# Shifting a unit's scan steps by two slots, and counting a pair of comparisons only once, in a two-layer recurrent kernel

## The chip, the core and the metric

The kernel runs on one core of a Trainium2 chip. The metric is the device time of one execution in microseconds. The engines are PE (TensorE, matrix products), DVE (VectorE), ACT (ScalarE), POOL (GpSimd) and SP (SyncE, which here only issues DMAs). Each engine works through its own queue in order; semaphores tie the queues together.

## What is computed

The input x is 4 sequences of 1024 tokens with 128 features. Two layers follow each other, each of the form x = x + s * silu(f):

```
xn = layernorm(x);  s = retention(xn)                 # layer 0
f = w3(gelu(h2(gelu(h1(silu(w1 xn) * (w2 xn))))))     # ternary weights
x = x + s * silu(f)

xn = layernorm(x)                                     # layer 1
u, gate = split(xn @ W_in + b_in)
xc = silu(causal_conv(u, 4 taps))
B, C = split(xc @ W_x + b_x)                          # 16 states
h[t] = a * h[t-1] + xc[t] * B[t]                      # for each feature and state
s = ((sum over states of C[t] * h[t] + D * xc[t]) * silu(gate)) @ W_out + b_out
score = xn @ w_router                                 # the 512 best of 1024 tokens
f = xn + [token is chosen] * sigmoid(score) * mlp(xn)
x = x + s * silu(f)
```

A token is chosen if fewer than 512 tokens of its sequence have a higher score, an equal score counting by the lower index. So each token's rank is a count of comparisons with all 1024 tokens.

## The kernel before

The work is cut into 8 units, each half a sequence (512 tokens); units 2b and 2b+1 are the halves of sequence b. Features or (state, feature) pairs lie on the 128 partitions and tokens along the free dimension.

The order is written out by hand. Periods p = -1 to 8 have 16 slots each, and every engine's `slot(p, s)` says what it issues in slot s. `units(p)` names what is in work: v = p+1 is in layer 0's products (`z1`, `z2`, `hidden("h1")`, `hidden("h2")`, `ffn_out`), w = p+2 is being normalised for it, n = p is in the first part of layer 1 (norm, convolution, gate, B, C, score), t = p-1 in ranking, the MLP's second product and the output of the scan, and e = p-2 in the output projection. An engine that is late in a slot holds up all that stands behind it in its own queue.

The scan of a unit has 16 steps, each 8 features x 16 states on the partitions. Step k of unit u runs through these:

- SP loads the features' rows of xc, repeated for the 16 states, from a copy in HBM (`spread_x`, L418), up to four steps ahead, into one of `NROWS` = 5 buffers.
- DVE multiplies them by B (`times_b`, L1336), for the first `BSTEPS` = 3 steps from SBUF (`Bt`), then from a copy in PSUM (`bbank`) that ACT makes (`keep_B`, L740); then it scans (`scan`, L1359). In even units it copies the last column for the next unit (L1363).
- POOL multiplies by C (`weigh_states`, L548).
- PE sums over the states, four steps at a time (`gather_y(u, quad)`, L1071), into `ybank`; the first also adds D * xc (L1066). DVE takes the sum (`gate_y`, L1368).

`scanned(p, s)` says which step a slot holds. `LEAD` is 8: unit p's step 0 is in slot 8 of period p and step 15 in slot 7 of period p+1.

POOL has besides: `low_hidden` (L510), the low parts of layer 0's hidden values (the products there are split into a high and a low part), in slots 1 to 4, 6 to 9 and 11 to 14, each ahead of that slot's `weigh_states`; `rstd_l0` in slot 8, on which ACT's normalisation of w hangs, `low_xn`, `scale_q`, `add_output`, `weigh_update`, `add_tokens` and `add_residual`.

`hidden(kind, v, m)` on PE (L932) gives one of four blocks of 128 hidden values. ACT takes it twice (L642, L643), and POOL makes its low part; `hidden("h2", v, 0)` (slot 10) needs the low parts of all four "h1" blocks. The last layer-0 product `ffn_out` (slot 15) needs the low parts of the "h2" blocks. ACT takes its result (`gate_l0`, L662, tile `sc`), and DVE's `residual_l0` (L1257) in slot 0 of the next period waits for that. PE writes layer 0's results and the MLP's first products (`mod_up`, L1045) alternately into two banks `bank0a`, and waits for ACT to have taken the last but one.

Ranking: DVE's `compare(u, pos)` (L1305) compares the scores of unit u's tokens with 128 tokens of its own half, in slots 11 to 14 of period u, and `compare_other(u)` (L1316) with the 512 of the other half at once, in slot 10 of period u+1 (slot 0 for the last unit). Each gives ones and zeros in `beats` (bf16). PE sums them over the partitions by a product with a matrix of ones (`rank`, L1039), in slots 7, 9 and 12, into `bank1d`, and DVE's `token_weights` (L1322, slot 12) compares the count with 512.

## Time and profile before

| | |
|---|---|
| median of 3 runs | 546.79 us (545.92 to 547.64) |
| the profiled execution | 545.56 us, its span 543.8 us |
| PE, DVE, POOL, ACT busy | 82%, 75%, 74%, 54% of the span |
| mean granted clock of PE | 0.95 of full speed |

The span runs from the first to the last instruction; 1.8 us of the execution lie outside it. A row of a timeline gives the start in us, the duration, engine, line, operation, tiles, count, and in brackets the idle time of the engine just before it with what ended that. Starts of successive rows can overlap the ends, since an engine begins the next instruction before the last one has drained.

### The profile page before, as it was taken

What the parts mean: (1) busy time and instruction counts of PE and PEld (TensorE: products, weight loads), DVE (VectorE), ACT (ScalarE), POOL (GpSimd) and SP (SyncE); (2) the same over time, 40 slices, a digit from 0 to 9 for tenths busy, and PEclk for the clock granted to TensorE, in tenths of its full rate; (3) what the DMA queues carried; (4) which work ended last, traced back from release to release, by engine and by line L of the source; (5) the groups of instructions that cost most, each with busy time, mean ns of one, the idle gap of its engine ahead of it and who ended that gap; (6) DMA issues with size and microseconds to landing.
All of it is one profiled execution on the core that took longest, in us unless ns stands there. A gap on an engine that the chain in (4) does not pass through costs nothing.

```text
span 543.8 us, 6040 instructions
## 1 busy us (share of the span) xinstructions
PE 443.4 (82%) x1777; PEld 259.0 (48%) x1791; DVE 407.9 (75%) x659; ACT 291.4 (54%) x475; POOL 404.7 (74%) x316
## 2 busy tenths in 40 slices
PE   0796978898889897989899888989798999485743
PEld 0575645644564455545565456445554464131211
DVE  2282144959788977989598959898789779958985
ACT  3664736774567545763676366745676447313300
POOL 1673543887599959985999769985999599855582
PEclk9997979899999999999999999999999999978865
DMA  8300006311513143221532162214321332215220
GB/s 316 136 20 4 1 0 175 85 51 40 155 60 86 50 125 108 77 77 47 152 96 78 37 176 77 79 39 118 115 79 58 96 99 78 78 44 165 85 74 19
DMA packets 25379, 46.97 MB, mean 86 GB/s; under 512 B 3072, under 2 KB 4096, under 8 KB 25088
## 3 DMA queue, kind: packets, MB, share of 16 engines
q1 hardware_dynamic: 24336, 45.13, 28.1%
q10 hardware_dynamic: 1008, 1.41, 0.8%
q8 instruction: 18, 0.29, 0.2%
q14 instruction: 17, 0.14, 0.1%
HBM read 42.33 MB, written 4.19 MB: 86 GB/s over the span
## 4 chain that ended last, share of the span: by engine, by line
POOL 35%; DVE 23%; issue 17%; PE 16%; ACT 5%; DMA 1%; SPq 0%; DVEq 0%; POOLq 0%; ACTq 0%
POOL hs L548 15%; DVE hs L1359 10%; PE bank0a L932 7%; DVE xbank L1336 7%; POOL hidAl L510 6%; POOL hidBl L510 5%; PE bank1a L1012 2%; POOL xnTl L492 2%; POOL g L526 2%; POOL g L522 2%; DMA Bt<-w_in 1%; POOL xr L530 1%; POOL q L499 1%; PE ybank L1071 1%; DVE st L1262 1%
## 5 line engine op out<-in xcount | busy, mean ns | idle before, releaser
L548 POOL TENSOR_TENSOR hs<-hs,Ct 128x512 f32<-128x512 f32 x127 | 184.6, 1459 | 32.6 <-DVE hs L1359 19.7
L510 POOL TENSOR_TENSOR hidAl<-plain,hidAh 128x512 fp32r<-128x512 f32 x48 | 64.6, 1346 | 37.7 <-ACT hidAh L643 31.3
L1359 DVE TENSOR_TENSOR_SCAN hs<-decay,carry,xbank 128x512 f32<-128x512 f32 x63 | 80.5, 1278 | 7.6
L510 POOL TENSOR_TENSOR hidBl<-plain,hidBh 128x512 fp32r<-128x512 f32 x48 | 66.1, 1378 | 26.6 <-ACT hidBh L643 18.7
L1359 DVE TENSOR_TENSOR_SCAN hs<-decay,xbank 128x512 f32<-128x512 f32 x64 | 78.0, 1219 | 5.6 <-DVE xbank L1336 0.5
L1336 DVE TENSOR_TENSOR xbank<-xs,bbank 128x512 f32<-128x512 f32 x104 | 71.4, 687 | 1.3
L642 ACT ACTIVATE plain<-bank0a,col 128x512 f32<-128x512 f32 x64 | 44.2, 690 | 45.2 <-PE bank0a L932 44.0
L932 PE MATMUL bank0a<-hidBh,hTh 128*128 128x512 f32 x128 | 57.7, 451 | 1.7 <-ACT q L675 1.7
L932 PE MATMUL bank0a<-hidAh,hTh 128*128 128x512 f32 x128 | 57.0, 445 | 1.7 <-ACT q L675 1.7
L932 PE MATMUL bank0a<-hidAl,hTh 128*128 128x512 f32 x128 | 51.6, 403 | 0.0
L932 PE MATMUL bank0a<-hidBl,hTh 128*128 128x512 f32 x128 | 50.7, 396 | 0.0
L1071 PE MATMUL ybank<-hs,gat 128*32 128x512 f32 x254 | 36.8, 646 | 16.2 <-POOL hs L548 16.2
L1336 DVE TENSOR_TENSOR xbank<-xs,Bt 128x512 f32<-128x512 f32 x24 | 27.3, 1136 | 25.3 <-ACT Bt L630 22.6
L1012 PE MATMUL bank1a<-ynT,w_conv 128*128 128x512 f32 (+3 forms) x64 | 36.1, 673 | 0.0
L1305 DVE SCALAR_TENSOR_TENSOR beats<-srow,scol,earlier 128x512 bf16<-128x512 f32 x32 | 34.9, 1089 | 0.0
L750 ACT ACTIVATE fh<-bank0a,col 128x512 f32<-128x512 f32 x32 | 21.3, 687 | 24.3 <-PE bank0a L1045 24.2
L1045 PE MATMUL bank0a<-ynT,lw 128*128 128x512 f32 x64 | 33.8, 634 | 0.0
L630 ACT ACTIVATE xc<-bank1a,b_conv 128x512 f32<-128x512 f32 x8 | 5.5, 687 | 45.9 <-PE bank1a L1012 45.9
L932 PEld LDWEIGHTS bank0a<-hidAh,hTh 128*128 128x128 f32 x128 | 24.7, 193 | 10.8 <-ACT q L675 2.5
L932 PEld LDWEIGHTS bank0a<-hidBh,hTh 128*128 128x128 f32 x128 | 24.2, 189 | 11.3 <-issue 3.1
L1257 DVE TENSOR_TENSOR sc<-bank0d,sc 128x512 f32<-128x512 f32 x8 | 5.5, 692 | 31.1 <-ACT sc L662 31.1
L1054 PE MATMUL bank1d<-fh,w2l 128*128 128x512 f32 x56 | 28.5, 594 | 0.0
(184 smaller groups left out, 951.7 us busy)
## 6 DMA issues: line engine op xcount, KB each, us to landing
xs<-x_rows SPq DMA_DIRECT2D x128, 256.0 KB, 3.4
xt<-x_tok SPq DMA_DIRECT2D x8, 256.0 KB, 4.5
xr<-x_feat SPq DMA_DIRECT2D x8, 256.0 KB, 7.6
x_rows<-xc SPq DMA_DIRECT2D x8, 256.0 KB, 2.0
out<-xr SPq DMA_DIRECT2D x7, 256.0 KB, 2.2
fh<-h_w SPq DMA_DIRECT2D x1, 1024.0 KB, 10.0
hs<-h_w SPq DMA_DIRECT2D x1, 1024.0 KB, 11.9
lw<-l_w ACTq DMA_DIRECT2D x1, 640.0 KB, 5.4
```

The source lines that it names most:

```text
L510: pool.tensor_tensor(low[:, m, :], plain[:, k % NPLAIN, :], high[:, m, :].bitcast(F32), ALU.subtract).then_inc(hidden_low, 1)
L548: pool.tensor_tensor(h, h, Ct[:, hs_(u)], ALU.mult).then_inc(p_ready, 1)
L642: act.activation(plain[:, k % NPLAIN, :], bank[:], ACT.Gelu, scale=scale(kind + "_s", m))
L750: act.activation(fh[:, m, :], bank[:], ACT.Gelu_apprx_tanh, bias=scale("b1", m)).then_inc(l0_act_done, 1)
L932: last = pe.matmul(bank[:], w, x, start=(start and n == 0), stop=(stop and n == len(passes) - 1))
L1012: last = pe.matmul(bank1a[:, s:HALF], w_conv[:, k, :], ynT[:, t % NYNT, 0:HALF - s], start=(s == 0), stop=(k == 0))
L1045: pe.matmul(bank[:], W_1[:, ck(m)], ynT[:, t % NYNT, :], start=True, stop=True).then_inc(l0_act_full, 1)
L1054: last = pe.matmul((bank0d if t == UNITS - 1 else bank1d)[:], w2l[:, kt, :], fh[:, kt, :], start=(kt == 0), stop=(kt == KT - 1))
L1071: pe.matmul(ybank[rows, :], gat[:, at:at + P // QUAD], hs[:, step(u, QUAD * quad + j) % NSTATES, :], start=False, stop=(quad == NGRP // QU ...
L1305: dve.scalar_tensor_tensor(bt, row, s_i, earlier[:, at:at + HALF], ALU.subtract, ALU.is_lt).then_inc(beats_ready, 1)
L1336: dve.tensor_tensor(xbank[:], xs[:, i % NROWS, :], b, ALU.mult).then_inc(xb_ready, 1)
L1359: dve.tensor_tensor_scan(hs[:, i % NSTATES, :], decay[:, gr:gr + 1].broadcast_to([P, HALF]), xbank[:], 0.0 if u % 2 == 0 else carry[:, k:k ...
```

## The change

The scan of each unit starts two slots later. `LEAD` becomes 10: unit p's step 0 is in slot 10 of period p, and step 15 in slot 9 of period p+1. The other parts follow: `gather_y` quads 1, 2 and 3 go from PE's slots 1, 4, 8 to 3, 6, 10 and quad 0 from 14 to 15; `gate_y` goes from DVE's slot 9 to 12, the last unit's finish from 8 to 10, `keep_B` from ACT's slot 8 to 11. SP issues the row loads of a unit's first four steps one by one, four steps ahead in the sequence over all units, rather than together in slot 6.

`compare_other` exists only for even units u. It makes four comparisons of 512 columns instead of one of 2048, each "my score is at least theirs", and each also gives the sum over its 512 columns (`accum_out`), which is for each token of the other half how many of this half are at least as high. PE subtracts the comparisons by a matrix of minus ones (so the threshold is 512 - 512 in even units), and for the odd unit it adds the four sums by fp32 products with the identity, 128 columns each, in place of four bf16 products of 512.

```
-LEAD = NGRP // 2
+LEAD = 10
...
+def beats_of(u):
+    return u // 2 * (CH + CPH) + u % 2 * CH
...
+        minus_ones = sb("minus_ones", [P, P], BF16)
+        counts = sb("counts", [P, CPH])
...
-                if n is not None and s == 6:
+                if n == 0 and s == 6:
                     for k in range(NROWS - 1):
-                        spread_x(n, k)
+                        spread_x(0, k)
                 u, k = scanned(p, s)
-                if u is not None and k + NROWS - 1 < NGRP:
-                    spread_x(u, k + NROWS - 1)
+                if u is not None and step(u, k + NROWS - 1) <= LAST:
+                    spread_x(*divmod(step(u, k + NROWS - 1), NGRP))
...
+            pool.memset(minus_ones[:], -1.0).then_inc(consts_set, 1)
...
-                    act.wait_ge(beats_ready, (t - 1) * CH)
+                    act.wait_ge(beats_ready, beats_of(t - 1))
...
                         score_columns(n)
-                        keep_B(n)
...
                     hidden("h2", v, s - 10)
+                if n is not None and s == 11:
+                    keep_B(n)
...
-                    pe.wait_ge(beats_ready, r + 1)
-                    pe.matmul(bank1d[:], ones[:], beats[:, r % NBEATS, :], start=(pos == 0),
-                              stop=(pos == CH - 1)).then_inc(l1_dve_full if pos == CH - 1 else ranked, 1)
+                    full = l1_dve_full if pos == CH - 1 else ranked
+                    if u % 2 == 1 and pos >= CPH:
+                        j = pos - CPH
+                        pe.matmul(bank1d[:, ck(j)], counts[:, j:j + 1].broadcast_to([P, P]), ident[:], start=False,
+                                  stop=(pos == CH - 1)).then_inc(full, 1)
+                        return
+                    pe.wait_ge(beats_ready, beats_of(u) + pos + 1)
+                    pe.matmul(bank1d[:], ones[:] if pos < CPH else minus_ones[:], beats[:, r % NBEATS, :],
+                              start=(pos == 0), stop=(pos == CH - 1)).then_inc(full, 1)
...
-                    if s in (1, 4) and t is not None:
-                        gather_y(t, 1 if s == 1 else 2)
+                    if s in (3, 6) and t is not None:
+                        gather_y(t, 1 if s == 3 else 2)
...
-                    if s == 8 and t is not None:
+                    if s == 10 and t is not None:
                         gather_y(t, 3)
...
-                    if t == UNITS - 1 and s == 9:
+                    if t == UNITS - 1 and s == 11:
                         project_last()
...
-                    if n is not None and s == 14:
+                    if n is not None and s == 15:
                         gather_y(n, 0)
...
             def compare_other(u):
-                other = u // 2 * 2 + 1 - u % 2
-                dve.wait_ge(l1_act_done, done(L1_ACT, ("score_col", other)))
+                dve.wait_ge(l1_act_done, done(L1_ACT, ("score_col", u + 1)))
                 if u > 0:
                     full1(("rank", u - 1))
-                s_i = scol[:, u // 2 % 2, cs_(other)].rearrange("p (c o) -> p c o", o=1)
-                row = srow[:, hs_(u)].rearrange("p (o i) -> p o i", o=1)
-                dve.tensor_tensor(beats[:, CPH:], row.broadcast_to([P, CPH, HALF]), s_i.broadcast_to([P, CPH, HALF]),
-                                  ALU.is_le if u % 2 else ALU.is_lt).then_inc(beats_ready, CPH)
+                for j, c in enumerate(chunks(u + 1)):
+                    dve.tensor_scalar(beats[:, CPH + j, :], srow[:, hs_(u)], scol[:, u // 2 % 2, c:c + 1], 0.0, ALU.is_ge,
+                                      ALU.add, accum_out=counts[:, j:j + 1]).then_inc(beats_ready, 1)
...
-                dve.scalar_tensor_tensor(g1[:, hs_(t)], bank1d[:], float(TOPK), g1[:, hs_(t)],
+                dve.scalar_tensor_tensor(g1[:, hs_(t)], bank1d[:], float(TOPK if t % 2 else TOPK - HALF), g1[:, hs_(t)],
...
-                    if compare_slots(t)[CPH] == s:
+                    if t % 2 == 0 and compare_slots(t)[CPH] == s:
                         compare_other(t)
...
-                    if t == UNITS - 1 and s == 8:
+                    if t == UNITS - 1 and s == 10:
                         finish_last()
-                    elif t < UNITS - 1 and s == 9:
+                    elif t < UNITS - 1 and s == 12:
                         gate_y(t)
```

## Rows read from the trace of the kernel before

**Rows 1.** The page: part 1, and the engines' shares of part 4's chain.
```profile
PE 443.4 (82%) x1777; PEld 259.0 (48%) x1791; DVE 407.9 (75%) x659; ACT 291.4 (54%) x475; POOL 404.7 (74%) x316
...
POOL 35%; DVE 23%; issue 17%; PE 16%; ACT 5%; DMA 1%; SPq 0%; DVEq 0%; POOLq 0%; ACTq 0%
```

**Rows 2.** Waits of DVE over the span: total us, times, longest.
```profile
DVE xbank L1336 <- ACT Bt L630: 22.6, 7, 9.5
DVE Bt L1368 <- PE ybank L1071: 19.2, 6, 3.5
```

**Rows 3.** Timeline of DVE: four of the eight `residual_l0`, at the ends of periods.
```profile
118.33 0.69 DVE L1257 TENSOR_TENSOR sc<-bank0d,sc 128x512 f32<-128x512 f32 x1 [6.32 <-ACT sc L662]
...
233.28 0.69 DVE L1257 TENSOR_TENSOR sc<-bank0d,sc 128x512 f32<-128x512 f32 x1 [1.25 <-ACT sc L662]
...
291.92 0.69 DVE L1257 TENSOR_TENSOR sc<-bank0d,sc 128x512 f32<-128x512 f32 x1 [1.17 <-ACT sc L662]
...
464.73 0.69 DVE L1257 TENSOR_TENSOR sc<-bank0d,sc 128x512 f32<-128x512 f32 x1
```

**Rows 4.** Timeline of DVE in the period from 233.28 to 291.92.
```profile
259.89 1.29 DVE L1336 TENSOR_TENSOR xbank<-xs,Bt 128x512 f32<-128x512 f32 x1 [1.86 <-ACT Bt L630]
...
271.63 3.32 DVE L1316 TENSOR_TENSOR beats<-srow,scol 128x2048 bf16<-128x2048 f32 x1
```

**Rows 5.** Timeline of POOL in the same period.
```profile
259.36 1.27 POOL L510 TENSOR_TENSOR hidBl<-plain,hidBh 128x512 fp32r<-128x512 f32 x1 [5.16 <-ACT hidBh L643]
260.59 1.74 POOL L548 TENSOR_TENSOR hs<-hs,Ct 128x512 f32<-128x512 f32 x1
...
271.53 1.27 POOL L510 TENSOR_TENSOR hidBl<-plain,hidBh 128x512 fp32r<-128x512 f32 x1
272.76 4.59 POOL L548 TENSOR_TENSOR hs<-hs,Ct 128x512 f32<-128x512 f32 x2
...
289.03 1.27 POOL L510 TENSOR_TENSOR hidAl<-plain,hidAh 128x512 fp32r<-128x512 f32 x1
```

**Rows 6.** Timeline of PE in the same period.
```profile
246.38 1.13 PE L905 MATMUL bank0d<-xn,xt 128*128 128x128 f32 x8 [0.79 <-DVE plain L1250]
247.44 1.06 PE L1071 MATMUL ybank<-hs,gat 128*32 128x512 f32 x8
...
267.79 1.06 PE L1071 MATMUL ybank<-hs,gat 128*32 128x512 f32 x8 [1.28 <-POOL hs L548]
...
273.33 0.50 PE L932 MATMUL bank0a<-hidBh,hTh 128*128 128x512 f32 x1 [0.58 <-ACT q L675]
...
284.37 1.02 PE L1066 MATMUL ybank<-xc,d_diag 128*128 128x512 f32 x2
...
286.32 1.98 PE L1045 MATMUL bank0a<-ynT,lw 128*128 128x512 f32 x4
...
290.36 0.50 PE L932 MATMUL bank0a<-hidAh,w3h 128*128 128x512 f32 x1 [0.48 <-POOL hidAl L510]
```

**Rows 7.** Timeline of ACT in the same period.
```profile
272.70 0.58 ACT L675 ACTIVATE q<-bank0a 128x512 f32<-128x512 f32 x1
...
284.63 1.27 ACT L750 ACTIVATE fh<-bank0a,col 128x512 f32<-128x512 f32 x2
```

**Rows 8.** Timeline of DVE in period 7, slots 6 to 10.
```profile
485.08 0.75 DVE L1391 SCALAR_TENSOR_TENSOR g<-bank1d,col,g 128x512 f32<-128x512 f32 x1 [4.29 <-PE bank1d L1094]
...
490.16 0.70 DVE L1336 TENSOR_TENSOR xbank<-xs,Bt 128x512 f32<-128x512 f32 x1 [2.21 <-DMA xs<-x_rows]
...
492.38 0.70 DVE L1336 TENSOR_TENSOR xbank<-xs,Bt 128x512 f32<-128x512 f32 x1
...
497.73 2.27 DVE L1316 TENSOR_TENSOR beats<-srow,scol 128x2048 bf16<-128x2048 f32 x1
```

**Rows 9.** Timeline of PE in period 7, slot 4.
```profile
475.79 1.94 PE L1071 MATMUL ybank<-hs,gat 128*32 128x512 f32 x8 [1.08 <-POOL hs L548]
```

**Rows 10.** DVE's groups by line and form: busy us, mean ns | idle before.
```profile
L1250 DVE SCALAR_TENSOR_TENSOR plain<-bank0d,col,plain 128x512 f32<-128x512 f32 x16 | 11.9, 741 | 8.4 <-ACT plain L650 5.3 <-PE bank0d L932 3.1
```

More of the change, by code:

```diff
@@ L579, in slot @@
                     add_output(e)
-            pool.wait_ge(consts_set, 3)
+            pool.wait_ge(consts_set, 4)
             rstd_l0(0)
@@ L1187, in _ @@
             rest(exact=False, first=True)
-            pe.wait_ge(consts_set, 3)
+            pe.wait_ge(consts_set, 4)
             pe.wait_ge(l1_params, 16 * NPARAM_L1)
@@ L1432, in slot @@
                         stats_l0(w)
-            dve.wait_ge(consts_set, 3)
+            dve.wait_ge(consts_set, 4)
             stats_l0(0)
```

## Prediction

> **What bounds the kernel now.** I read the page first. In it PE, DVE and POOL are all 74 to 82% busy, and the chain that ended last runs over POOL 35%, DVE 23% and PE 16% [rows 1]. No engine is the bound all the time, so I went to the timelines of one period. The clock that ends a period is DVE's `residual_l0` (L1257). It waits for ScalarE's `sc`, which waits for PE's `ffn_out`. Six periods lie between 118.33 and 464.73 us [rows 3], 57.7 us each, and they look alike. All times below are from the one that ends at 291.92.
>
> In it three stretches follow each other. (A) From the residual to PE's `outer` at 246.38 DVE works without a break, and PE waits for it (0.79) [rows 6]. (B) PE then runs `gather_y(2)`, the convolution and the first `hidden("h1")`. ScalarE takes that, and POOL, idle for 5.16 us, starts on it at 259.36 [rows 5]. (C) POOL is then busy without a break until its last `low_hidden` at 289.03, for which PE's last `ffn_out` step waits only 0.48 us [rows 5, 6]. So POOL's queue is the chain here, and PE is 0.5 us behind it. That 0.5 us matters more than POOL's 35%: what is taken from POOL is worth no more than 0.5 us until PE gets shorter too.
>
> **What the change takes away.** (1) DVE's waits for `B` before a unit's first step (22.6 us, seven times) go: at slots 8 and 9 it has steps 14 and 15 of the old unit [rows 2, 4]. DVE still isn't the bound there, since it waits for PE again right after (19.2 us before `gate_y`) [rows 2]. This idle time moves to slot 12: `token_weights` stands ahead of `gate_y` and waits for PE's ranks, which lie behind `hidden("h2")` 0 and 1. I give it nothing inside a period.
> (2) The wide comparison. It takes DVE 3.32 us at 271.63, and POOL's two products beside it take 4.59 instead of 2 x 1.27 us: 2.05 us of POOL, once a unit [rows 4, 5]. In odd units it goes. In even units four `tensor_scalar` with a sum take its place. The trace has none with a sum. The nearest row is the 512-column operation with a column scalar, 741 ns [rows 10], 0.65 from start to start. I take 0.75 each, 3.0 us together; bounds 2.6 (four without a cost for the sum) and 4.4 (four slowed as the two-input ones are). On DVE that is -0.7 to +1.1 us, in a stretch where it will idle.
> (3) On PE, `gather_y(2)`, 1.0 us (247.44), leaves the stretch before the first `hidden("h1")`. `gather_y(1)` comes in at slot 3 instead, largely in the 0.79 us for which `outer` waits [rows 6]. Everything from the convolution on starts 0.9 us earlier, POOL's queue too: 258.45.
>
> VectorE's contention with POOL is where the Trainium skill bears on the case. The page "SBUF — State Buffer", section "Who interferes with whom", says that a DVE instruction with two SBUF inputs contends with a GpSimd one that reads SBUF, and that `tensor_scalar` with an accumulator output does not. The trace agrees with the first half (4.59 us for two products) and has nothing on the second; by it the even units lose the 2.05 us as well, otherwise they keep about 1.8 of them. The page "VectorE: DVE Perf Modes", section "Two Vector instructions with no wait between them", says that such an operation is two instructions, so eight would stand for one, which speaks against the change in even units; by it the 3.0 us would be rather the 4.4, and the sum below would not move, since DVE waits behind it. No row shows it.
>
> **What it adds.** (4) `gather_y(t, 3)` now stands at slot 10 on PE, directly ahead of `hidden("h2", v, 0)`. It needs the product of step 15, which POOL's queue has in slot 9, behind `low_hidden("h1", 3)`. Before, step 15 was in slot 7, and PE waited 1.28 us for it where it had nothing urgent (267.79). `hidden("h2")` then began at 273.33, right after ScalarE's `q` (272.70) [rows 6, 7]. Worked out: before, POOL starts `low_hidden("h1", 0)` at 259.36 and the product at slot 9 at 272.80 (behind 271.53 + 1.27), 13.44 us with two operations lengthened by 0.45 (one is the 1.74 at 260.59) because DVE reads two SBUF tiles. After, the same list starts at 258.45. DVE now reaches the steps that take `Bt` from SBUF and the first comparison while POOL is in this list, so 3 or 4 operations are lengthened: one or two more, +0.45 to +0.9. Step 15's product thus starts at 272.35 to 272.8, ends 1.25 to 1.7 later, and the gather takes 1.1: `hidden("h2")` starts at 274.7 to 275.2, **1.4 to 1.9 us later**; I take 1.7. Lower bound: no lengthened operation at all, 273.3, +0.
> (5) `gather_y(n, 0)` goes from slot 14 to slot 15, behind the third and fourth `mod_up`. Before, it and its diagonal product (284.37 to 286.32) covered ScalarE's table load and first gelu of the MLP. The third `mod_up` writes into the bank which that gelu reads; its result is out at 285.3 [rows 6, 7]. Now PE wants to start it at 284.37 and waits **1.0 us**. The gather behind it isn't shortened.
> (6) What goes with it: POOL is no longer last. Its final `low_hidden` (289.03 now) has 0.9 + 2.05 us less in front of it, less the lengthened operations and one wait for the later `hidden("h2", 0)`: I get 288 to 289.6, and PE needs it at about 292. So the 0.48 us wait at 290.36 goes: **-0.5**. So does all of POOL's gain from (2).
>
> A period thus becomes 1.7 + 1.0 - 0.5 = 2.2 us longer; the 0.9 of (3) is in the 1.7 already. Where the lengthened operations are only two, or `outer` is delayed less, it is 1.5. I take 1.9, and six periods: **+11.4**. Nothing later takes it back: it ends in PE, on which (A) hangs through `sc`. DVE, which waits 1.17 us for `sc` now [rows 3], starts its slot 12 only 1.7 later and so keeps a wait.
>
> Period 0 has no `t`, so only (5), half covered: **+0.6**.
>
> The last periods. In period 7 there is no layer 0, and DVE waits 4.29 us for `project_out` (485.08) and 2.21 for the first rows (490.16) [rows 8]. The two extra steps of unit 6 (2.2 us each, 490.16 to 492.38) fall behind 485.08 and fill the second wait. The convolution starts about 1.4 us earlier, because the gather of 1.94 us that waited for POOL (475.79) is gone from in front of it and a shorter wait takes its place [rows 9]: bounds 0 and 2.2. Unit 7 then starts at 485.08 - 1.4 + 0.65 + 3 x 2.2 = 490.9, 0.7 later. From there DVE sets the end: +0.7 (four for one, unit 6), -2.2 (no comparison with the other half in unit 7; the one at 497.73 takes 2.27, nearly alone) [rows 8]. **-0.8**, bounds -1.7 and +1.0. The fourth slot set of ranks in odd units (four fp32 products of 128 columns for four bf16 ones of 512) stands where PE's load is about equal; the extra memset lies in the start-up wait. Both nothing. The new order of the row loads keeps four steps of lead; nothing.
>
> **Sum.** 545.56 + 0.6 + 11.4 - 0.8 = 557.2 us for the profiled execution. The median of the runs is 1.2 above that execution, so 558.4; I say 558.
>
> **Rivals.** *R1, faster: POOL's chain was the bound, and it shortens.* For it: POOL 35% of the chain, 2.05 us a unit, 22.6 us of waits for `B`. It comes about if PE's `hidden("h2")` isn't held by step 15, that is if that product ends by 272.2. Then a period is 0.9 (3) and 0.5 (6) shorter, -8.4 in six, given back by up to 6 where (5)'s 1.0 isn't hidden, and -0.8 at the end: 537 to 543. It decides at a start of `hidden("h2")` of 272.8 in this period's time. Against it: POOL's order is fixed, and even with no contention I get 273.3. 0.14.
> *R2, cancelled:* DVE's two-input operations fall beside POOL's small ones, (4) is 0, and (5) less 0.5 is left: 3 us in six, +0.6 - 0.8: 547 to 550. 0.12, half of it within 0.3% (what a measurement of this kernel can tell from no change).
> *R3, the sum form contends:* four more lengthened operations in units 0, 2, 4 and 6, 1.8 us each ahead of step 15: 4 to 7 us more, 562 to 565. 0.10.
> *Forecast,* 551 to 562: 0.64.
>
> Faster 0.14, same 0.06, slower 0.80. The range takes in R2 and most of R3: 547 to 564.
>
> **What would show it.** Right: in a middle period PE waits for POOL `hs` (L548) just before the gather at slot 10, 1 to 3 us, and `hidden("h2")` starts over 41.2 us after the residual that began the period (it was 40.05); PE waits about 1 us for ScalarE's `fh` before the third `mod_up`; POOL has gaps ahead of `low_hidden("h2", 0)`; POOL's two products of 4.59 us are gone; residuals are about 59.6 us apart; DVE's waits for `Bt` are gone and one for PE's ranks of 4 us or more has come. Wrong: residuals 56 us apart, and no wait before that gather.

## The result, and the profile after

The changed kernel takes 566.99 us (median of 4 runs, 563.87 to 569.07) against 546.95 us (median of 4, 545.92 to 547.64): ratio 1.036, 95% interval 1.031 to 1.041, so 20 us slower. The profiled execution took 563.87 us, its span 562.1. In all medians and ratios here, runs over 1.5% above the fastest of the same kernel are left out as slow runs: one of the kernel before (650.84), three of the six of "changed, gather 3 behind h2" (its profiled one among them) and one of "the same, gather 1 at slot 2".

The page of the changed kernel, parts 1 and 4, answers to [rows 1]:

```profile
PE 450.1 (80%) x1807; PEld 265.3 (47%) x1807; DVE 402.6 (72%) x683; ACT 290.4 (52%) x475; POOL 388.7 (69%) x317
...
PE 33%; DVE 20%; POOL 20%; issue 15%; ACT 9%; DMA 1%; SPq 0%; DVEq 0%; ACTq 0%; POOLq 0%
```

DVE and POOL have less to do than before (5 and 16 us). PE is busy 6.7 us longer, and it has taken POOL's place at the head of the chain: 33% for 16%.

The residuals of the changed kernel, DVE's timeline, for [rows 3]:

```profile
120.52 0.69 DVE L1272 TENSOR_TENSOR sc<-bank0d,sc 128x512 f32<-128x512 f32 x1 [3.44 <-ACT sc L670]
...
240.67 0.69 DVE L1272 TENSOR_TENSOR sc<-bank0d,sc 128x512 f32<-128x512 f32 x1 [2.30 <-ACT sc L670]
...
301.61 0.69 DVE L1272 TENSOR_TENSOR sc<-bank0d,sc 128x512 f32<-128x512 f32 x1 [2.19 <-ACT sc L670]
...
485.91 0.69 DVE L1272 TENSOR_TENSOR sc<-bank0d,sc 128x512 f32<-128x512 f32 x1 [2.29 <-ACT sc L670]
```

Six periods take 485.91 - 120.52 = 365.4 us, and took 346.4: **19.0 us more, 3.2 a period**. That is the result. The load phase is 3.2 us longer (first residual at 67.03 for 63.80; the kernels below have it anywhere from 64.6 to 69.5, so this is not the change), period 0 is 1.0 shorter and what follows the last residual 2.9 shorter. The loss is not even: the six periods are 2.2, 3.0, 2.3, 4.5, 2.3 and 4.7 us longer than theirs before (the one from 240.67 is the third).

The first surprise is in a column that I hadn't read before predicting, the granted clock. Stretches from residual to residual, changed kernel first, then the kernel before (busy us of each engine with instructions, PE's granted clock, DMA share, GB/s):

```profile
180.10:240.70 60.60, 53.22 (x224) 31.79 (x223) 46.00 (x77) 34.97 (x59) 47.43 (x38) 0.94 0.33 88
240.70:301.60 60.90, 53.27 (x224) 31.52 (x223) 50.84 (x89) 34.91 (x59) 48.08 (x38) 0.97 0.30 86
301.60:363.70 62.10, 54.34 (x224) 32.32 (x223) 45.85 (x77) 34.87 (x59) 47.39 (x38) 0.95 0.30 86
```
```profile
175.70:233.30 57.60, 51.70 (x218) 30.32 (x219) 48.80 (x80) 35.05 (x59) 49.53 (x39) 1.00 0.33 92
233.30:291.90 58.60, 52.10 (x222) 30.73 (x223) 49.70 (x80) 34.98 (x59) 49.71 (x39) 1.00 0.33 91
```

Before, PE had its full 2.4 GHz in all six periods. After, it is below it in every one (0.94 to 0.97). Where, PE's timeline of the changed kernel around slot 10 shows, in the period from 240.67:

```profile
277.88 0.65 PE L893 MATMUL bank0a<-ident,xn 128*128 128x128 f32 x4 [2.41 <-ACT xn L692]
280.31 0.67 PE L1086 MATMUL ybank<-hs,gat 128*32 128x512 f32 x4 [1.78 <-POOL hs L556]
...
281.76 0.80 PE L941 MATMUL bank0a<-hidBh,hTh 128*128 128x512 f32 x1
282.35 0.63 PE L941 MATMUL bank0a<-hidBl,hTh 128*128 128x512 f32 x1
282.78 0.63 PE L941 MATMUL bank0a<-hidBh,hTh 128*128 128x512 f32 x1
...
285.30 0.39 PE L941 MATMUL bank0a<-hidBh,hTh 128*128 128x512 f32 x1
```

The first row of `hidden("h2")` stands 41.09 us behind the residual (it was 40.05). PE idles 2.41 us, does 0.65 us of transposes, idles 1.78 us for step 15's product, and then works at half speed: the matmuls of 512 columns stand 0.43 us apart (282.35, 282.78), and 0.23 apart once it is over. A period later the same happens in stretch A as well:

```profile
311.47 0.73 PE L941 MATMUL bank0d<-xnTh,w12h 128*128 128x512 f32 x1 [2.11 <-DVE sc L1241]
311.99 0.63 PE L941 MATMUL bank0d<-xnTl,w12h 128*128 128x512 f32 x1
312.42 1.91 PE L1069 MATMUL bank1d<-fh,w2l 128*128 128x512 f32 x2
314.12 0.99 PE L1000 MATMUL bank1a<-ident,yn 128*128 128x128 f32 x4
315.05 1.06 PE L1086 MATMUL ybank<-hs,gat 128*32 128x512 f32 x8
316.04 1.16 PE L914 MATMUL bank0d<-xn,xt 128*128 128x128 f32 x8
```

The pair of `mod_down` takes 1.91 us for 1.02, and `outer` starts 14.43 us behind the residual; in the same period before it was 12.52. The wait ahead of it alone doesn't decide it: in the period from 240.67 PE waited 2.31 us at the same place and went on at full speed.

### The profile page after: what moved, and what is told of

It is laid out like the page before. It is cut to its first block, busy times and chain, and to the rows that moved or that the text cites. A ratio compares the mean times of both kernels' runs of the same rounds, so it can differ in the third digit from the quotient of the medians.

```text
span 562.1 us, 6106 instructions
## 1 busy us (share of the span) xinstructions
PE 450.1 (80%) x1807; PEld 265.3 (47%) x1807; DVE 402.6 (72%) x683; ACT 290.4 (52%) x475; POOL 388.7 (69%) x317
## 4 chain that ended last, share of the span: by engine, by line
PE 33%; DVE 20%; POOL 20%; issue 15%; ACT 9%; DMA 1%; SPq 0%; DVEq 0%; ACTq 0%; POOLq 0%
PE bank0a L941 17%; DVE hs L1372 9%; POOL hs L556 7%; DVE xbank L1349 5%; PE ybank L1086 4%; POOL hidAl L518 3%; POOL hidBl L518 3%; PE bank0a L1060 2%; PE bank1a L1021 2%; POOL g L530 2%; ACT L758 2%; ACT plain L650 2%; DMA Bt<-w_in 1%; POOL xr L538 1%; POOL q L507 1%
## 5 line engine op out<-in xcount | busy, mean ns | idle before, releaser
L556 POOL TENSOR_TENSOR hs<-hs,Ct 128x512 f32<-128x512 f32 x127 | 171.3, 1353 | 33.0 <-DVE hs L1372 19.9
L518 POOL TENSOR_TENSOR hidAl<-plain,hidAh 128x512 fp32r<-128x512 f32 x48 | 64.6, 1346 | 44.7 <-ACT hidAh L651 37.0
L518 POOL TENSOR_TENSOR hidBl<-plain,hidBh 128x512 fp32r<-128x512 f32 x48 | 67.4, 1406 | 38.8 <-ACT hidBh L651 28.3
L1086 PE MATMUL ybank<-hs,gat 128*32 128x512 f32 x254 | 39.9, 697 | 26.9 <-POOL hs L556 26.9
L941 PE MATMUL bank0a<-hidBh,hTh 128*128 128x512 f32 x128 | 59.0, 461 | 0.0
L1320 DVE SCALAR_TENSOR_TENSOR beats<-srow,scol,earlier 128x512 bf16<-128x512 f32 x32 | 37.8, 1182 | 3.4 <-ACT scol L713 3.4
L1349 DVE TENSOR_TENSOR xbank<-xs,Bt 128x512 f32<-128x512 f32 x24 | 31.1, 1296 | 10.0 <-ACT Bt L638 9.6
L1021 PE MATMUL bank1a<-ynT,w_conv 128*128 128x512 f32 (+3 forms) x64 | 34.4, 646 | 0.0
L1335 DVE SCALAR_TENSOR_TENSOR g<-bank1d,g 128x512 f32<-128x512 f32 x8 | 5.5, 689 | 37.9 <-PE bank1d L1050 28.5
L1069 PE MATMUL bank1d<-fh,w2l 128*128 128x512 f32 x56 | 32.6, 676 | 0.0
```

What stands on the lines that cost most here:

```text
L518: pool.tensor_tensor(low[:, m, :], plain[:, k % NPLAIN, :], high[:, m, :].bitcast(F32), ALU.subtract).then_inc(hidden_low, 1)
L556: pool.tensor_tensor(h, h, Ct[:, hs_(u)], ALU.mult).then_inc(p_ready, 1)
L941: last = pe.matmul(bank[:], w, x, start=(start and n == 0), stop=(stop and n == len(passes) - 1))
L1021: last = pe.matmul(bank1a[:, s:HALF], w_conv[:, k, :], ynT[:, t % NYNT, 0:HALF - s], start=(s == 0), stop=(k == 0))
L1069: last = pe.matmul((bank0d if t == UNITS - 1 else bank1d)[:], w2l[:, kt, :], fh[:, kt, :], start=(kt == 0), stop=(kt == KT - 1))
L1086: pe.matmul(ybank[rows, :], gat[:, at:at + P // QUAD], hs[:, step(u, QUAD * quad + j) % NSTATES, :], start=False, stop=(quad == NGRP // QU ...
```

## The experiments

Medians are of 6 runs (4 for the changed kernel, 12 for the last, 3 and 5 for the two kernels named above); ratios are to the kernel before, on the same chip, with 95% intervals. The kernels ran on several chips, on which the kernel before takes 545.7 to 547.0 us, so a difference of medians is uncertain by about 1 us more than its runs say. The last column is the six periods of the profiled execution.

| kernel | us | ratio | six periods |
|---|---|---|---|
| before | 545.7 to 547.0 | 1 | 346.4 |
| changed | 567.0 | 1.036 (1.031 to 1.041) | 365.4 |
| shift alone | 584.9 | 1.070 (1.066 to 1.073) | 388.6 |
| comparisons alone | 538.4 | 0.986 (0.983 to 0.989) | 340.4 |
| changed, gather 3 behind h2 | 562.3 | 1.026 (1.020 to 1.032) | 363.4 |
| the same, gather 0 at slot 14 | 562.1 | 1.029 (1.025 to 1.033) | 360.5 |
| the same, gather 1 at slot 2 | 552.2 | 1.012 (1.008 to 1.016) | 349.5 |
| the same, with filling matmuls | 550.5 | 1.009 (1.006 to 1.012) | 348.5 |
| changed, with filling matmuls | 560.8 | 1.028 (1.025 to 1.032) | 361.8 |
| changed, gather 1 at slot 2 | 563.2 | 1.029 (1.026 to 1.032) | 366.2 |
| comparisons alone, gather 3 late | 551.8 | 1.011 (1.008 to 1.015) | 352.4 |
| the same, with filling matmuls | 543.3 | 0.992 (0.989 to 0.995) | 344.4 |
| comparisons alone, POOL's update late | 531.9 | 0.972 (0.970 to 0.975) | 333.6 |
| changed, gathers moved, update late | 546.3 | 1.001 (0.998 to 1.003) | 344.4 |

**1. The two edits apart.** The comparison edit on the kernel before (`LEAD` and all places of gathers as before), and the shift with the old `compare_other` in all units.

```diff
-LEAD = NGRP // 2
+LEAD = 10
...
-                    if compare_slots(t)[CPH] == s:
+                    if t % 2 == 0 and compare_slots(t)[CPH] == s:
```

> The changed kernel with the old comparisons with the other half in all units (the shift alone). If the comparison edit is harmless, this is slower than the changed kernel by 0 to 4 us (2.05 us of POOL in odd units, of which a part reaches slot 10's wait). If the edit in even units costs something (its accumulating operations, or the ranks' fp32 products in odd units), this is faster than the changed kernel: 560 to 565.

> The kernel before with the comparison edit alone (steps not shifted). By the reading that PE stands 0.5 us behind POOL: six times 0.5 and 2 to 3 us at the end, 541 to 545. If POOL's chain was worth its full 2.05 us in a period: 533 to 538. If the new ranks cost PE as much as POOL gains: 546 to 548.

Both went further than I had expected. The comparison edit alone is **8 us faster** than the kernel before, next to the 533 to 538 that I had written down for POOL's chain being worth its full 2.05 us. The shift alone is **38 us slower**, outside everything written down, and the edit is worth 18 us on the shifted kernel (584.9 to 567.0). The shift is thus the loss, and it changes what the comparison edit is worth. POOL's, DVE's and PE's timelines of the shift alone, in the period from 247.63:

```profile
283.35 3.06 POOL L477 TENSOR_TENSOR rstd<-ve,half_neg 128x4 f32<-128x4 f32 x1
```
```profile
282.83 2.71 DVE L1317 TENSOR_TENSOR beats<-srow,scol 128x2048 bf16<-128x2048 f32 x1 [2.86 <-ACT scol L705]
```
```profile
288.42 1.12 PE L885 MATMUL bank0a<-ident,xn 128*128 128x128 f32 x4 [4.46 <-ACT xn L684]
```

Without its waits for `B`, DVE is at the comparison earlier. It now falls beside POOL's `rstd_l0` of slot 8 (3.06 us for 1.02), where before it fell beside products of slots 9 and 10 (4.59) [rows 5]. (In the periods from 182.35 and 312.90 it falls beside the `low_hidden` in front of `rstd_l0`, which takes 3.31 us.) ScalarE's `norm_l0` waits for `rstd_l0`, and PE's `retention_in` for that: 4.46 us of idle PE, half speed behind it (transposes 1.12 for 0.66). The 2.05 us that I knew how to price had changed place. No run separates this from the rest of the 18 us.

In even units the sum form costs nearly nothing. DVE's timeline of the changed kernel, and POOL's beside it:

```profile
274.28 0.75 DVE L1329 TENSOR_SCALAR_CACHE_REDUCE beats<-srow,scol 128x512 bf16<-128x512 f32 x1 [1.59 <-ACT scol L713]
274.95 0.08 DVE L1329 DVE_READ_ACCUMULATOR beats<-srow,scol 128x1 f32 x1
274.95 0.74 DVE L1329 TENSOR_SCALAR_CACHE_REDUCE beats<-srow,scol 128x512 bf16<-128x512 f32 x1
```
```profile
274.83 1.03 POOL L485 TENSOR_TENSOR rstd<-ve,half_neg 128x4 f32<-128x4 f32 x1
...
276.09 1.27 POOL L556 TENSOR_TENSOR hs<-hs,Ct 128x512 f32<-128x512 f32 x1
```

0.67 us from start to start, 2.7 for four, and POOL's operations beside them keep their 1.03 and 1.27.

**2. The gathers put back, one after the other.** `gather_y(t, 3)` behind `hidden("h2", 0)`; then `gather_y(n, 0)` at slot 14 too; then `gather_y(t, 1)` at slot 2 too; then the last of them alone.

```diff
-                    if s == 10 and t is not None:
-                        gather_y(t, 3)
...
                         hidden("h2", v, s - 10)
+                    if s == 10 and t is not None:
+                        gather_y(t, 3)
...
-                    if n is not None and s == 15:
+                    if n is not None and s == 14:
                         gather_y(n, 0)
...
-                    if s in (3, 6) and t is not None:
-                        gather_y(t, 1 if s == 3 else 2)
+                    if s in (2, 6) and t is not None:
+                        gather_y(t, 1 if s == 2 else 2)
```

> The changed kernel with one line moved: gather_y(t, 3) stands behind hidden(h2, 0) in slot 10 instead of ahead of it. Theory W (the wait for step 15's product and the half-speed stretch behind it are most of the loss, 2 to 3 us a period): the wait for POOL hs ahead of slot 10's gather goes, the first hidden(h2) matmuls run 0.24 us apart again, hidden(h2) starts less than 39 us after the residual, and the time falls by 12 to 18 us, to 549 to 555. Theory G (term (4) as forecast, 1.7 us a period, and no part of the clock): 556 to 558. Theory C (the comparisons or the uncovered gelu carry the loss): less than 4 us, 563 or more.

> The same, and gather_y(n, 0) back at slot 14 ahead of the third mod_up. Term (5) says 1.0 us a period: 5 to 6 us below the kernel with only gather 3 moved, 543 to 549. Against it: ffn_out or POOL's last low_hidden is then what PE waits for, and less than 2 us come. Of the two gathers together theory W says at or below the kernel before (546.8).

> The kernel with gather 0 ahead of the third mod_up and gather 3 behind hidden(h2, 0), and besides gather_y(t, 1) one slot earlier (slot 2 instead of 3), ahead of the z2 product for which PE waits on DVE's sc. If what stretch A lost is PE's longer wait there (2.3 us against 1.8, and half-speed rows behind it): outer is back at 13.1 us behind the residual (13.8 to 14.4 now in such periods), and 0.5 to 1.5 us a period come back: 553 to 559. If not: 561 to 563.

> The changed kernel with gather_y(t, 1) alone one slot earlier (slot 2 instead of 3). The other kernels say that z2's third product waits 2.3 us at slot 3 with nothing left for PE to do there, and that the gather behind it is on PE's path, at half speed in some periods: outer back at 13.1 and 12.5 us behind the residual, 1.0 to 1.6 us a period, 557 to 561. If the gain of 9.4 us seen with gathers 0 and 3 moved too needed those moves: 563 or more.

The first two expectations missed. With gather 3 behind `hidden("h2", 0)` the wait for the product is gone and `hidden("h2")` starts at 37.1 to 40.1 us behind the residual (38.7 to 40.1 before the change); and yet four of the six periods stay at 61 to 62 us in both kernels. PE's timeline of the kernel with gathers 3 and 0 moved:

```profile
279.23 0.66 PE L893 MATMUL bank0a<-ident,xn 128*128 128x128 f32 x4 [2.44 <-ACT xn L692]
280.47 0.50 PE L941 MATMUL bank0a<-hidBh,hTh 128*128 128x512 f32 x1 [0.58 <-ACT q L683]
...
282.07 0.63 PE L941 MATMUL bank0a<-hidBl,hTh 128*128 128x512 f32 x1
282.50 0.63 PE L941 MATMUL bank0a<-hidBh,hTh 128*128 128x512 f32 x1
```

The idle time ahead of `retention_in` is still there, since nothing stands in it any more, and the half speed too, from 281.65 on. The gather (1.66 us at that speed) has only changed sides. So the wait for POOL was the visible part. What counts is that gather 3 had filled a hole of PE, and that the hole is now empty while the gather lies on PE's path.

Gather 0 back at slot 14 gives nothing that these runs can tell (562.3 and 562.1), though the 0.84 us wait for the gelu is gone: PE now stands 0.2 to 0.3 us ahead of the diagonal product, for which the trace names no releaser. It starts at 294.65, and POOL's product of step 3, for which the gather waits, ends at 294.55.

Gather 1 one slot earlier gives 9.9 us on top of these two (9.4 and 552.6 in the expectations are from all six runs). Alone, 563.2 for 567.0 is hardly more than the runs can tell: the intervals just overlap (1.031 and 1.032), and the six periods of the profiled executions are no shorter (366.2 for 365.4). That is the "563 or more" of its expectation. In both kernels the third product of `z2` waits 1.1 us instead of 2.3 (0.9 instead of 2.1 in every second period), and `outer` stands at 13.0 to 13.1 and at 12.5 us in turn, as before. Alone, that gain ends at slot 10: `hidden("h2")` still starts at 40.0 to 41.3, behind POOL's product, and PE's two idle times there (2.4 and 1.8 us in the period from 242.72) are followed by half speed in nearly all periods (clock 0.94 in five of six).

**3. PE kept busy in its idle time.** Matmuls on constant weights, into the bank that the next job overwrites: eight ahead of `retention_in` and four ahead of slot 10's gather in the changed kernel, eight ahead of `retention_in` in the one with gathers 3, 0 and 1 moved, twelve there in the next experiment's kernel.

```diff
+                def keep_busy(job, times):
+                    bank = open0a(job)
+                    for _ in range(times):
+                        pe.matmul(bank[:], hTh[:, 0, 0, ck(0)], hTh[:, 1, 0, :], start=True, stop=True)
...
+                    if w is not None and v is not None and s == 9:
+                        keep_busy(("xnT", w), 8)
                     if w is not None and s == 9:
                         retention_in(w)
```

> The changed kernel, with matmuls on constant data put into PE's two idle times around slots 9 and 10: eight of 512 columns ahead of retention_in and four ahead of slot 10's gather, into the bank that the next job overwrites (extra work, nothing left out). Theory I (PE's clock falls after it has idled there, and this is 1.5 us of every period, more where half-speed rows reach into stretch A): the gather takes 1.06 us again, the first hidden(h2) matmuls stand 0.24 us apart, the granted clock of a middle period is 0.98 or more, and the time falls by 8 to 14 us, to 553 to 559, although PE does more. Theory L (the clock falls with the work done, or has nothing to do with the idle time): the clock stays at 0.94 to 0.97 and the time at 566 or above.

> The last one with eight such matmuls ahead of retention_in. Theory I: the wait of 2.44 us there is followed by full speed, hidden(h2, 0) takes 1.9 us instead of 3.0 and the gather behind it 1.06 instead of 1.66: 8 to 11 us below the kernel without them. What is left above the comparison edit alone (538.4) is then the gather that stands in no gap any more, about 1 us a period: 543 to 548. Theory L: no faster than the kernel without them.

The changed kernel gets faster with more work: 6.2 us by the medians, 4.3 by the ratios (the chips differ), less than I had written down. The other goes from 552.2 to 550.5 us, which lies within the scatter of its runs (549.1 to 554.6). The clock is at 1.00 in two of six periods of the first (none without the fill) and in four of the second (two without it). Three of the other four of the changed kernel lose speed in stretch A, where nothing was filled (`outer` at 14.4 to 14.9 us), and one at slot 10, where the four filling matmuls themselves already take 1.78 us and the gather behind them 1.94. In the second kernel one period loses speed in spite of the fill (PE still waits 1.49 us behind it), and the last one, which has no fill. One period of the second, first without the fill, then with it:

```profile
297.50:357.50 60.00, 54.53 (x224) 32.09 (x223) 45.10 (x77) 34.97 (x59) 47.52 (x38) 0.94 0.31 88
```
```profile
296.60:354.30 57.70, 53.56 (x232) 31.96 (x231) 45.06 (x77) 34.84 (x59) 47.51 (x38) 1.00 0.31 92
```

Eight matmuls more, and PE is 1.0 us less busy, its clock 1.00 for 0.94, the period 2.2 us shorter (59.96 to 57.72 by the residuals). `hidden("h2")` starts at 38.2 us in both. That is the price of the half speed in this period.

**4. The gather's place by itself.** On the comparison edit alone, with no step shifted, only gather 3 and `gate_y` are late; then the same with filling matmuls.

```diff
-                    if s == 8 and t is not None:
+                    if t is not None and s == (8 if t == UNITS - 1 else 10):
                         gather_y(t, 3)
...
-                    elif t < UNITS - 1 and s == 9:
+                    elif t < UNITS - 1 and s == 12:
                         gate_y(t)
```

> The comparison edit alone (538.4), steps not shifted, with only gather_y(t, 3) at slot 10 ahead of hidden(h2, 0) and gate_y at slot 12, for all units but the last. Its product is ready long before, so this is the gather's place by itself: PE has nothing left between hidden(h1) and retention_in. Theory I: 1.06 us of gather, and 1.1 to 1.6 us of half speed behind the longer idle time, in six or seven periods: 552 to 556. Theory L: the gather's 1.06 us alone: 543 to 546. If PE had slack there: 538 to 540.

> The comparison edit with gather 3 and gate_y late (551.8), and twelve 512-column matmuls on constant data in PE's idle time ahead of retention_in. Splits its 13.4 us: by the rows 1.06 us of gather on PE's path in six periods is 6.4, and the rest, 7 us, is half speed behind the idle time. So 544 to 547 here, transposes 0.66, gather 1.06. If the fill does nothing: 551 to 553.

Without the shift, this alone costs 13.4 us: 538.4 becomes 551.8. That is a little under half of what the shift costs beside the comparison edit (538.4 to 567.0, 28.6 us). The product is long ready, and PE waits for nothing but `xn`. PE's timelines, without the fill and with it:

```profile
280.44 1.11 PE L892 MATMUL bank0a<-ident,xn 128*128 128x128 f32 x4 [3.72 <-ACT xn L692]
281.48 1.94 PE L1085 MATMUL ybank<-hs,gat 128*32 128x512 f32 x8
283.35 0.80 PE L940 MATMUL bank0a<-hidBh,hTh 128*128 128x512 f32 x1
283.94 0.63 PE L940 MATMUL bank0a<-hidBl,hTh 128*128 128x512 f32 x1
```
```profile
274.71 0.66 PE L892 MATMUL bank0a<-ident,xn 128*128 128x128 f32 x4 [0.98 <-ACT xn L692]
275.30 1.06 PE L1085 MATMUL ybank<-hs,gat 128*32 128x512 f32 x8
276.29 0.50 PE L940 MATMUL bank0a<-hidBh,hTh 128*128 128x512 f32 x1
276.63 0.39 PE L940 MATMUL bank0a<-hidBl,hTh 128*128 128x512 f32 x1
```

Twelve matmuls of pure waste in a period make the kernel 8.6 us faster by the medians. In the six periods of the profiled executions the late gather costs 12.0 us (340.4 to 352.4). Of these 8.0 go with the fill (344.4), half speed behind the hole. The other 4.0 are 0.7 in four of the periods, the gather itself (of the 1.06 that it takes), 1.5 in one, where PE ran at half speed ahead of `outer` too, and 0.3 less than nothing in the last.

**5. Toward a faster kernel.** The hole's end is set by `rstd_l0`, and POOL's queue has `weigh_update` (1.74 us in most periods) ahead of it, which nobody needs before slot 12. It goes to slot 9, on the comparison edit alone and on the shifted kernel with gathers 3, 0 and 1 moved.

```diff
-                if t is not None and s == (1 if t == UNITS - 1 else 6):
+                if t is not None and s == (1 if t == UNITS - 1 else 9):
                     weigh_update(t)
```

> The comparison edit alone, and POOL's weigh_update(t) at slot 9 instead of slot 6, behind the product. It takes 1.74 us out of POOL's queue ahead of rstd_l0, on which norm_l0, PE's retention_in and hidden(h2) hang. If that chain sets hidden(h2)'s start: retention_in at 37.1 us behind the residual instead of 38.8, a period 1.0 to 1.7 us shorter, 528 to 533. If POOL's last low_hidden then ends last instead: 536 to 539.

> The shifted kernel with gathers 0, 1 and 3 moved (552.6) and weigh_update at slot 9. The same 1.7 us ahead of retention_in: 541 to 546. Since it stays above the unshifted one by the gather that has no gap (1 us a period) and the product that gather 0 waits for (0.5): not below 536.

531.9 us, **2.8% below the kernel before**, six periods of 55.6, the clock at 1.00 in all of them. PE's and POOL's timelines of it, in the period from 234.96:

```profile
268.24 1.06 PE L1085 MATMUL ybank<-hs,gat 128*32 128x512 f32 x8
...
272.54 0.66 PE L892 MATMUL bank0a<-ident,xn 128*128 128x128 f32 x4 [0.91 <-ACT xn L692]
```
```profile
269.38 1.02 POOL L485 TENSOR_TENSOR rstd<-ve,half_neg 128x4 f32<-128x4 f32 x1
...
274.45 1.29 POOL L530 TENSOR_TENSOR g<-g,ffn 128x512 f32<-128x512 f32 x1
```

`retention_in` stands at 37.6 us for 38.8, and the gather waits for nothing. The shifted kernel gains about as much (552.2 to 546.3, 5.9 us) and ends where the kernel before is. In every pair that was tried the kernel without the shift is the faster one.

## Why the prediction was wrong

The direction was right, the size was not: 20 us where I said 11, outside the range (547 to 564). For the one period that it worked on, its total was right: 2.2 us by its steps, rounded down to 1.9, and 2.3 measured (60.94 us for 58.64). That was luck, since two of its steps were off by about as much in opposite directions there: `hidden("h2")` starts 1.04 us later where I took 1.7, and half speed adds 0.86 where I had nothing. The other five periods were taken to be like this one, and lost 3.3 us on average. Its sum also has a slip without consequence: 545.56 + 0.6 + 11.4 - 0.8 is 556.8, not 557.2, and with the 1.2 for the median it is 558.0. Taken by its own steps, for that period, with the others beside it:

- **Step (4), the start of `hidden("h2")`.** Right in kind: the wait for POOL's product is there, 1.78 us. I took 1.7 us later. In this period it is 1.04, and 2.10, 2.08, 3.69 and 1.18 in the others that have it: 2.0 on average. The spread comes from stretch A (3.69 is the period with `outer` at 14.43) and from the speed of the gather (1.94 us there, for 1.52 in this one). My reason for the lateness was wrong too: I had 3 or 4 of POOL's operations in this list lengthened. Here it is two, as before the change, and the list up to step 15's product takes 13.29 us for 13.44. So the product comes at least 0.7 us earlier than I had it, and the gather, at half speed in part, gives some of that back. POOL's timeline, its first and its last row:

```profile
265.71 1.28 POOL L518 TENSOR_TENSOR hidBl<-plain,hidBh 128x512 fp32r<-128x512 f32 x1 [4.11 <-ACT hidBh L651]
...
279.00 2.94 POOL L556 TENSOR_TENSOR hs<-hs,Ct 128x512 f32<-128x512 f32 x2
```

- **Constant speed of PE: the step that failed.** The sum took every duration of PE from a trace in which the clock was 1.00. From `hidden("h2")` to the ranks it takes 4.94 us for 4.08 here. I had counted that PE would idle longer and had asked only who waits for whom. The fills show that half speed behind the idle time costs 4 to 6 us in the changed kernel at least, and 8.6 in the one with the late gather. PE's busy time says how much there can be in all: over the six periods it is 320.3 us in the changed kernel and 308.1 with the comparisons alone, where PE has the same products and a clock of 1.00 throughout. So 12 us of busy time go with the lower clock, where the sum had nothing. How much of the 12 lies on the path isn't shown.
- **Step (3), 0.9 us earlier.** Right in this period, wrong in half of the six. POOL starts on `h1` 25.04 us behind the residual in this period (26.08 before), but at 25.80 in the next (25.04 before). I put gather 1 "largely in the 0.79 us for which `outer` waits" and looked only at where it arrives. Where it left, at slot 1, PE then waited 2.3 us for DVE's `sc` instead of 1.8. Moving it back by one slot brought `outer` back to its place in every period, and gave 9.9 us where gathers 3 and 0 had been moved before.
- **Step (5), 1.0 us for the uncovered gelu.** The wait is there, 0.84 us. But it isn't given back by undoing the edit, because step 3's product comes late too.
- **Step (6), -0.5.** Right in kind, somewhat more: from `ffn_out` to the residual 2.96 us for 3.70.
- **Step (2), the comparisons.** The four sum operations, 3.0 us forecast, are 2.7. The third rival came nearest in time (562 to 565) by the wrong mechanism: no POOL operation is lengthened beside them. The page "SBUF — State Buffer", section "Who interferes with whom", of the Trainium skill says so, and the trace agrees. The page "VectorE: DVE Perf Modes", section "Two Vector instructions with no wait between them", of the Trainium skill calls such an operation two instructions, and the trace agrees: the second one shows, with 0.08 us. The price that I had drawn from it, 4.4 us for the four, isn't there; they stand 0.67 apart. That all of POOL's gain goes was wrong for the kernel before, where the edit alone gives 0.8 us in each full period, and wrong for the shifted one, where the wide comparison would have stood ahead of `retention_in`.
- **Step (1), DVE's waits.** Right: those for `Bt` are down to one of 9.6 us in period 0, and `token_weights` waits 37.5 us for PE's ranks. That DVE got nothing from it was right; that its being early could hurt POOL elsewhere I had not asked.
- **The other rivals.** R1 took POOL's chain for the bound. Its time (537 to 543) is what the comparison edit makes by itself (538.4), but there too PE's `retention_in` and `hidden("h2")` start where they did, and only the end of the period is shorter. R2 needed `hidden("h2")` on time; where it was on time (gather 3 behind it) most periods still were 61 us. And one sign of being right was missed in this period: `hidden("h2")` over 41.2 us behind the residual; it was 41.09.
- **Period 0 and the tail.** -1.0 for +0.6, and -2.9 for -0.8. The tail is 79.1 us before, 76.2 with both edits, 75.9 with the comparisons alone and 79.4 with the shift alone, so its gain goes with the comparisons. But each is one execution, and the other kernels with this edit have tails of 74.7 to 80.9 us, so a gain of 3 us there isn't shown. Period 0 has half-speed rows in all kernels (clock 0.91 to 0.97) and lies between 52.3 and 54.9; I did not follow that up.

Of the 20 us, in the order in which the kernels were undone: gather 3 to its side of `hidden("h2", 0)` 4.7 (its three runs lie between 556.1 and 562.6, so this is loose), gather 0 0.2 (nothing), gather 1 9.9, and 13.8 from 552.2 down to 538.4; the comparisons give back 8. I put the 13.8 down to the gather that has no hole, with the speed that goes with it, but no run shows that for this kernel. Of the profiled executions' 14.0 us only 9.1 lie in the six periods (349.5 to 340.4), and the two periods with the clock at 1.00 are 0.3 and 1.2 us longer than with the comparisons alone. The parts aren't additive: gather 1 gives 9.9 after the others and at most 3.8 before them.

**What stays open.** How much idle time, in what company, takes PE's speed away isn't settled. 2.31 us were followed by full speed and 2.11 by half, at the same place, and much shorter ones were followed by half speed as well. In the last kernel of the table PE waits 1.63 us before `retention_in` in the period from 295.13 (and 1.21 in the next):

```profile
330.35 0.66 PE L893 MATMUL bank0a<-ident,xn 128*128 128x128 f32 x4 [1.63 <-ACT xn L692]
331.59 0.50 PE L941 MATMUL bank0a<-hidAh,hTh 128*128 128x512 f32 x1 [0.58 <-ACT q L683]
...
332.53 0.63 PE L941 MATMUL bank0a<-hidAl,hTh 128*128 128x512 f32 x1
332.96 0.63 PE L941 MATMUL bank0a<-hidAh,hTh 128*128 128x512 f32 x1
```

The kernel before waits up to 1.8 us in its six periods and never loses speed. And no kernel has all idle times filled, so the total cost of half speed in the changed kernel is known only as at least 4 to 6 us, beside 12 us of longer busy time.

## What to carry to other kernels

An instruction of PE that stood in a gap cost nothing there and did two things: it used the gap and, in most periods, kept PE's clock up. When such a one is moved, price both ends: where it arrives, and the hole that it leaves. Before an edit is priced at a trace's durations, read the granted clock of each stretch; if it is 1.00 now and the edit lengthens an idle time of PE, keep a case in which the work behind it runs at half speed. And when an engine gets ahead, ask beside what its longest operation on two SBUF inputs will then stand: the same edit of the comparisons was worth 8 us of kernel in one place and 18 in another. And a period that is worked out in detail stands only for the periods that look like it: here every second one lost up to twice as much.

## What the hardware showed

In these kernels half speed (1.2 GHz) followed idle times of PE of 1.2 to 6.5 us, at the same places but not in every period, so the length of the last wait alone doesn't tell. The kernel before, with idle times of 1.8 us and less there, had full speed in all six periods, and the changed kernel, where the longest wait of a period is 2.3 to 4.5 us, in none. Work of no use put into the idle time kept the speed in five of six periods of the kernel with the late gather: 8.6 us gained by twelve matmuls a period. A `tensor_scalar` that also writes its sum costs DVE 0.67 us for 512 columns, start to start. No run has one of this size without a sum; the nearest operation, with a column scalar [rows 10], takes 0.64 to 0.67. It left POOL's operations beside it at 1.03 and 1.27 us. The wide two-input comparison held even POOL's tiny 128x4 operation for 2.0 us (3.06 for 1.02).
